# Quarter-array score products, an earlier weight subtraction and a shorter end of the expert stage

**Profiler page.** One profiled execution on the slowest core, in us unless ns is written; L12 is line 12 of the kernel. 1 busy time (PEld: TensorE's weight loads), 2 busy tenths in 40 slices (PEclk: granted clock), 3 DMA queues, 4 the chain that ended last, 5 costly groups with the idle time before them and its releaser, 6 DMA issues.

```text
span 607.6 us, 13326 instructions
## 1 busy us (share of the span) xinstructions
PE 525.6 (87%) x3849; PEld 497.2 (82%) x3849; DVE 388.7 (64%) x1109; ACT 350.7 (58%) x738; POOL 286.1 (47%) x415
## 2 busy tenths in 40 slices
PE   3878999999999750086999999999999999999990
PEld 3767998988988530075999999999999999999990
DVE  3468899888899888991433345545464646466563
ACT  3456888887888412034555555575757565656751
POOL 0132544543544200605544444466776777563654
PEclk9979999997999955567999999999999999999995
DMA  8241055146152110111000000011111111000000
GB/s 232 61 120 55 15 149 161 43 120 161 30 131 71 35 35 2 12 13 29 19 20 20 15 20 21 20 29 33 37 38 37 33 32 37 28 29 10 32 32 35
DMA packets 48974, 31.14 MB, mean 51 GB/s; under 512 B 14251, under 2 KB 46582, under 8 KB 48918
## 3 DMA queue, kind: packets, MB, share of 16 engines
q1 hardware_dynamic: 43974, 20.87, 13.5%
q0 software_dynamic: 4224, 8.75, 5.2%
q10 hardware_dynamic: 720, 0.82, 0.5%
HBM read 21.73 MB, written 8.69 MB: 50 GB/s over the span
## 4 chain that ended last, share of the span: by engine, by line
PE 51%; POOL 3%; issue 3%; DVE 2%; DMA 1%; ACT 0%; POOLq 0%; DVEq 0%
PE ps L1434 25%; PE ps L1452 17%; PE ps L1442 8%; POOL out_dram L1401 1%; PE ps L1465 1%; DMA bias_parts<-blo 0%; POOL wo L1276 0%; DMA xs<-rows_dram,idx 0%; POOL we L1278 0%; POOL blo L1283 0%; POOL xs L1296 0%; POOL bhi L1281 0%; DVE Lc L1065 0%; POOL we L1275 0%; POOL wts L1290 0%
## 5 line engine op out<-in xcount | busy, mean ns | idle before, releaser
L1434 PE MATMUL ps<-wts,xh 128*128 x624 | 155.7, 333 | 1.0 <-issue 1.0
L1606 DVE TENSOR_TENSOR h<-ps,sg 128x684 f32<-128x684 f32 x78 | 67.9, 871 | 113.3 <-PE ps L1434 113.3
L1452 PE MATMUL ps<-w2s,hT 115*128 (+1 forms) x936 | 117.5, 275 | 1.0 <-DVE xs L1617 1.0
L1412 POOL TENSOR_TENSOR xl<-xT,xh 127x128 fp32r<-127x128 f32 x156 | 68.3, 459 | 102.1 <-ACT xh L1509 97.1
L1452 PEld LDWEIGHTS ps<-w2s,hT 115*128 115x128 f32 (+1 forms) x936 | 110.7, 191 | 1.4 <-issue 1.4
L1434 PEld LDWEIGHTS ps<-wts,xh 128*128 128x128 f32 x624 | 105.9, 192 | 1.4 <-issue 1.3
L1434 PE MATMUL ps<-wts,xl 128*128 x312 | 100.4, 322 | 0.0
L1520 ACT ACTIVATE sg<-ps 128x684 f32<-128x684 f32 x78 | 57.9, 742 | 68.6 <-PE ps L1434 68.3
L1528 ACT ACTIVATE hT<-ps 114x768 f32<-114x768 f32 x78 | 63.2, 810 | 56.9 <-PE ps L1442 56.0
L1617 DVE SCALAR_TENSOR_TENSOR xs<-ps,xs 128x128 f32 x156 | 54.3, 348 | 36.2 <-PE ps L1452 30.5
L1401 POOL DMA_INDIRECT out_dram<-xs,idx x64 | 63.0, 984 | 24.4 <-issue 18.1
(11 more groups left out here) (281 smaller groups left out, 878.9 us busy)
## 6 DMA issues: line engine op xcount, KB each, us to landing
xt<-_attn_hidden_states_dram SPq DMA_DIRECT2D x8, 512.0 KB, 6.0
xres<-_attn_hidden_states_dram SPq DMA_DIRECT2D x7, 512.0 KB, 5.3
rows_dram<-x1s SPq DMA_DIRECT2D x7, 512.0 KB, 3.7
w2s<-in_L_ffn_W_dram SPq DMA_DIRECT2D x8, 171.0 KB
st<-in_L_ffn_Wg_dram SPq DMA_DIRECT2D x8, 171.0 KB, 3.1
st<-in_L_ffn_W_dram SPq DMA_DIRECT2D x8, 171.0 KB, 3.6
stl<-in_L_ffn_Wg_dram SPq DMA_DIRECT2D x8, 171.0 KB, 3.5
stl<-in_L_ffn_W_dram SPq DMA_DIRECT2D x8, 171.0 KB, 4.1
```

The costliest lines, as they stand in the source:

```text
L1412: v.tensor_tensor(xl[0:D - 1, i % 2, u, :], xT[0:D - 1, bass.ds(off[u], P)], xh[0:D - 1, i % 2, u, :].bitcast(F32), ALU.subtract).then_inc ...
L1434: mm = pe.matmul(ps[:, 2 * w + u, 0:HF], a[:, t % 2, u, :], wflat[:, bass.ds(w1[u] + (b + w * HF), HF)], start=(k == 0), stop=(k == 2))
L1452: mm = pe.matmul(ps[:, 6 + u, 0:D], hT[0:n, t % 2, u, k, :], w2flat[0:n, bass.ds(w1[2 + u] + k * D, D)], start=(k == 0), stop=(k == 2))
L1606: v.tensor_tensor(h[:, t % 2, :, :], ps[:, 2:4, 0:HF], sg[:, :, :], ALU.mult).then_inc(s["h_done"], 1)
```

**Timings so far.**

| | before |
|---|---|
| median of three runs | 608.26 us (607.52 to 608.27) |
| the profiled execution | 609.42 us, span 607.6 us |
| PE / PEld busy | 525.6 (87%) / 497.2 (82%) us |
| DVE / ACT / POOL busy | 388.7 (64%) / 350.7 (58%) / 286.1 (47%) us |
| PE busy from 45 to 203 us (phase 1) | 154.2 of 158 us |
| PE busy from 285 to 590 us (experts) | 304.9 of 305 us |

**Reference program.**

```python
chunks = x.reshape(B, 16, 64, 128); Xh = rfft(chunks, axis=2)      # 33 frequencies
X_low, X_high = Xh[:, :, :4], Xh[:, :, 4:]
# on the low 4, real and imaginary part each: 16 heads of 64, 4 key heads, 64 rows per batch
scores = einsum('bhqd,bhkd->bhqk', q, kk) / 8                      # block-causal mask
o = softmax(scores) @ v @ ow.T
# on the high 29: causal convolution of 7 taps, gelu, product, gate
x = layernorm(x + irfft(alpha * A_low + (1 - alpha) * X_low, A_high))
dist = sqrt(|x|^2 + |centroid|^2 - 2 x centroid.T)                 # E = 8
w, sel = top_k(dist, 2); w = softmax(w)
for e in range(8):
    h = silu(x @ Wg[e] + bg[e]) * (x @ W1[e] + b1[e])              # 128 -> 342
    out += we[:, e] * (h @ W2[e] + b2[e])
x = layernorm(x + out)
```

**Patch.** Scores: QB no longer holds a block diagonal. Each head's product uses a quarter of the array, 64 rows by 64 columns: head 0 of a pair on partitions 0 to 63, head 1 on 64 to 127. There are 16 products per part instead of 8, QB needs no zeroing, and ScalarE writes it in two instructions of 128 partitions instead of four of 64. GpSimd: the three small operations for the squares of batch t - 1 move from the end of its step to behind the first weight subtraction of the next step. Experts: the last iteration handles one unit, without the padding unit; its down products go to another PSUM bank and do not wait for the accumulation before them; VectorE may do up to nine pieces of the layer norm per iteration instead of six, and starts on a tile one to two iterations earlier; the groups of 8 end 24 tiles before the end instead of 16; the steps at which rows are scaled and scattered are computed from the pieces' schedule.

```diff
@@ -29,6 +29,7 @@
 SETTLE = ITER - NT
 UPAD = 2 * ITER
 WE = 4 * HF
+NORMS = 3
 GATS = 4
 CT = 16
 NCH = NT // CT
@@ -206,7 +207,7 @@
         YR = sb("YR", [P, NC, HR])
         YI = sb("YI", [P, NC, HI])
         G = sb("G", [P, 2, TB, C])
-        QB = sb("QB", [P, 2, NHP, 2, LT])
+        QB = sb("QB", [P, 2, NHP, LT])
         kT = sb("kT", [P, NKV, 2, LT])
         VB = sb("VB", [P, 2, NKV, 2, HD])
         xln = sb("xln", [P, 2, LT])
@@ -339,7 +340,7 @@
                 pe.transpose(ps[0:P, i // 4, i % 4 * P:i % 4 * P + r], a, ident[0:r, 0:r]).then_inc(s["prep_mm"], 1)
 
             pe.wait_ge(s["prep_cp"], 10)
-            pe.wait_ge(s["prep_cst"], 4)
+            pe.wait_ge(s["prep_cst"], 3)
             pe.matmul(ps[:, 6, 0:E], ones[:, :], cT2[:, :], start=True, stop=True).then_inc(s["prep_mm"], 1)
             pe.wait_ge(s["prep_cp"], 11)
 
@@ -424,12 +425,14 @@
                 if X:
 
                     pe.wait_ge(s["k_ev"], t + 1)
-                    pe.wait_ge(s["q_ev"], 4 * (t + 1))
+                    pe.wait_ge(s["q_ev"], 2 * (t + 1))
                     for i in range(2):
                         pe.matmul(ps[:, 4 + i, :], mqb[:, :], mkb[:, :], start=True, stop=False)
                         for n in range(NHP):
-                            mm = pe.matmul(ps[:, 4 + i, n * LT:(n + 1) * LT], QB[:, i, n, :, :].rearrange("p a t -> p (a t)"),
-                                           kT[:, n // 2, i, :], start=False, stop=(n == NHP - 1))
+                            for h in range(2):
+                                q0 = h * HD
+                                mm = pe.matmul(ps[q0:q0 + HD, 4 + i, n * LT:(n + 1) * LT], QB[q0:q0 + HD, i, n, :],
+                                               kT[q0:q0 + HD, n // 2, i, :], start=False, stop=(n == NHP - 1))
                         mm.then_inc(s["s_done"], 1)
                 if T:
 
@@ -605,13 +608,11 @@
                     if Y:
                         act.wait_ge(s["s_done"], 2 * t)
                     else:
-                        act.wait_ge(s["prep_cst"], 4)
+                        act.wait_ge(s["prep_cst"], 3)
                     for r in range(2):
                         act.wait_ge(s["proj_done"], 4 * t + r + 1)
-                        for h in range(2):
-                            q0 = h * HD
-                            nc.scalar.activation(QB[q0:q0 + HD, :, 4 * r:4 * r + 4, h, :].rearrange("p i n t -> p n i t"),
-                                                 ps[q0:q0 + HD, 4 + r, :].rearrange("p (n i t) -> p n i t", n=4, i=2),
+                        nc.scalar.activation(QB[:, :, 4 * r:4 * r + 4, :].rearrange("p i n t -> p n i t"),
+                                                 ps[:, 4 + r, :].rearrange("p (n i t) -> p n i t", n=4, i=2),
                                                  ACT.Copy).then_inc(s["q_ev"], 1)
                     act.wait_ge(s["proj_done"], 4 * t + 3)
                     nc.scalar.activation(kT[:, :, :, :].rearrange("p k i t -> p (k i t)"), ps[:, 6, :], ACT.Copy).then_inc(s["k_ev"], 1)
@@ -712,7 +713,6 @@
             v = nc.vector
             v.memset(ones[:, :], 1.0).then_inc(s["prep_cst"], 1)
             v.memset(cT[:, E:C], 0.0).then_inc(s["ct_zero"], 1)
-            v.memset(QB[:, :, :, :, :], 0.0).then_inc(s["prep_cst"], 1)
             v.memset(VB[:, :, :, :, :], 0.0).then_inc(s["prep_cst"], 1)
             v.memset(G[:, :, :, :], 0.0).then_inc(s["prep_cst"], 1)
             v.memset(XL[:, :, :, :], 0.0).then_inc(s["prep_cst"], 1)
@@ -721,10 +721,10 @@
             v.tensor_copy(mqb[:, :], mq[0:NC, :]).then_inc(s["prep_cst"], 1)
             v.tensor_copy(mkb[:, :], mk[0:NC, :]).then_inc(s["prep_cst"], 1)
             dve.wait_ge(s["prep_al"], 2)
-            dve.wait_ge(s["prep_cst"], 7)
+            dve.wait_ge(s["prep_cst"], 6)
             dve.wait_ge(s["prep_cp"], 11)
             v.memset(VT[:, :, :, :], 0.0).then_inc(s["prep_cst"], 1)
-            dve.wait_ge(s["prep_cst"], 8)
+            dve.wait_ge(s["prep_cst"], 7)
 
             def conv(t, i, first, taps):
 
@@ -941,11 +941,21 @@
             v.memset(c15[:, :], 1.5).then_inc(s["c15_done"], 1)
             pool.wait_ge(s["c15_done"], 1)
 
+            def squares(t):
+
+                pool.wait_ge(s["rstd_done"], t)
+                v.tensor_tensor(ya[:, :], y0[:, :], y0[:, :], ALU.mult).then_inc(s["newton"], 1)
+                v.tensor_tensor(yb[:, :], mv[:, :, 1], c128[:, :], ALU.mult).then_inc(s["newton"], 1)
+                pool.wait_ge(s["newton"], 8 * t)
+                v.tensor_tensor(sq[:, bass.ds((t - 1) * TB, TB)], ya[:, :], yb[:, :], ALU.mult).then_inc(s["sq_done"], 1)
+
             def step(t, X, Y, T):
                 if X:
 
                     pool.wait_ge(s["w_in"], 64 * (t + 1))
                     v.tensor_tensor(st[:, 0:2 * HF], st[:, 0:2 * HF], stl[:, :], ALU.subtract).then_inc(s["wsub_done"], 1)
+                    if T:
+                        squares(t - 1)
                     pool.wait_ge(s["whi_done"], t + 1)
                     e = bass.ds(t, 1)
                     v.tensor_tensor(wts[:, e, 2 * HF:4 * HF].rearrange("p a h -> p (a h)"), st[:, 0:2 * HF],
@@ -971,13 +981,9 @@
                     v.tensor_tensor(ya[:, :], mv[:, :, 0], y0[:, :], ALU.mult).then_inc(s["newton"], 1)
                     pool.wait_ge(s["newton"], 8 * (t - 1) + 6)
                     v.tensor_tensor(nmr[:, :], c0[:, :], ya[:, :], ALU.subtract).then_inc(s["rstd_done"], 1)
-                    pool.wait_ge(s["rstd_done"], t)
-                    v.tensor_tensor(ya[:, :], y0[:, :], y0[:, :], ALU.mult).then_inc(s["newton"], 1)
-                    v.tensor_tensor(yb[:, :], mv[:, :, 1], c128[:, :], ALU.mult).then_inc(s["newton"], 1)
-                    pool.wait_ge(s["newton"], 8 * t)
-                    v.tensor_tensor(sq[:, bass.ds((t - 1) * TB, TB)], ya[:, :], yb[:, :], ALU.mult).then_inc(s["sq_done"], 1)
 
             def tail():
+                squares(B - 1)
                 pool.wait_ge(s["last_rstd"], 1)
                 pool.wait_ge(s["sq_done"], B - 1)
                 v.tensor_tensor(ya[:, :], yl[:, :], yl[:, :], ALU.mult).then_inc(s["last_root"], 1)
@@ -1339,7 +1345,7 @@
 
     groups, k = [], 0
     while k < NT:
-        n = 8 if k < NT - 16 else 4 if k < NT - 4 else 2
+        n = 8 if k < NT - 24 else 4 if k < NT - 4 else 2
         groups.append((k, n))
         k += n
     return groups
@@ -1351,9 +1357,9 @@
         g[k] for k in ("ps", "cr", "ident", "idx", "steptab", "rows_dram", "out", "wts", "xs", "gat", "placed", "block"))
     out_rows = out.rearrange("b s d -> (b s) d")
     GAHEAD, TAHEAD = 4, 2
-    DONE = SETTLE + 3
     groups = finish_groups()
     group_of = [b for b, (_, n) in enumerate(groups) for _ in range(n)]
+    out_by = norm_steps(groups)
     with ExitStack() as ctx:
         def sb(name, shape, dt=F32):
             return ctx.enter_context(nc.sbuf_tensor(name, shape, dt))
@@ -1388,6 +1394,13 @@
 
         LAST = ITER + 1
 
+        def units(t):
+            return min(2, UNITS - 2 * t)
+
+        def low(t):
+
+            return 6 if t < ITER - 1 else 2
+
         @block.gpsimd
         def _(pool):
             v = nc.gpsimd
@@ -1407,14 +1420,14 @@
                     off = offsets(mybir.EngineType.Pool, i, 0, [XTOP] * 2)
                     if i == 0:
                         pool.wait_ge(s["prep"], 3)
-                    for u in range(2):
+                    for u in range(units(i)):
                         pool.wait_ge(s["xh_done"], 2 * i + u + 1)
                         v.tensor_tensor(xl[0:D - 1, i % 2, u, :], xT[0:D - 1, bass.ds(off[u], P)],
                                         xh[0:D - 1, i % 2, u, :].bitcast(F32), ALU.subtract).then_inc(s["xl_done"], 1)
                 if GATS <= t + GAHEAD < NT:
                     gather(t + GAHEAD)
                 for n in range(1 if t + GAHEAD < NT else 2):
-                    if sent < NT and normed_by(groups, group_of, sent, DONE) < t:
+                    if sent < NT and out_by[group_of[sent]] + 1 < t:
                         scatter(sent)
                         sent += 1
             for k in range(sent, NT):
@@ -1425,7 +1438,7 @@
         def _(pe):
             def up(t, w, w1):
 
-                for u in range(2):
+                for u in range(units(t)):
                     if w == 0:
                         pe.wait_ge(s["xh_done"], 2 * t + u + 1)
                     for k, (a, b) in enumerate(((xh, 0), (xh, 2 * HF), (xl, 0))):
@@ -1437,19 +1450,19 @@
 
             def turn(t):
 
-                for u in range(2):
+                for u in range(units(t)):
                     for k in range(3):
                         mm = pe.transpose(ps[0:HG, 4 + u, k * P:(k + 1) * P], h[:, t % 2, u, k * HG:(k + 1) * HG], ident)
                 return mm
 
             def down(t, w1):
 
-                if t:
+                if 0 < t < ITER - 1:
                     pe.wait_ge(s["acc_done"], 2 * t)
```

(80 more changed lines are left out.)

**After the run.** Change in run time: -1.2%.

The kernel takes 600.25 us (median of four runs, 599.73 to 602.22) beside 607.89 us (607.15 to 608.27) before: a ratio of 0.9882 with a 95% interval of 0.9857 to 0.9907, so 5.6 to 8.7 us less. The profiled execution took 602.22 us, its span is 600.2 us. The forecast was 600.1 us.

What follows compares the result with a forecast made beforehand. The prediction took TensorE to bound phase 1, busy 21.66 of 21.80 us a step. From 608.3 us it subtracted 4.5 for phase 1 and 3.7 for the expert stage's end: 600.1 us, range 594.5 to 605.0.

Steps and rivals of the forecast that it cites:

- both of its terms, 4.5 and 3.7 us: Savings subtracted from 608.3 us: 4.5 in phase 1 over eight steps, 3.7 at the end of the expert stage.
- the scores would cost less, by 0.6 us a half: Phase 1 scores: 32 quarter-array products replace 16 instructions taking 2.00 us a half, saving 0.6 us, 1.2 a step.
- 0.6 us of each step would stay, 4 to 5 us over eight steps: Phase 1: of 1.2 us saved a step, perhaps 0.6 stays, as the softmax chain runs through VectorE and GpSimd.
- the even share: Phase 1: the same saving, perhaps 0.6 us, in each of eight steps, 4 to 5 us together.
- moving the squares is off the path: GpSimd in phase 1: moving the squares frees 0.6 us at most, off the path.
- routing and the body of the experts stay: Routing and the body of the expert stage, where TensorE has no gaps, stay as they are.
- the end gives 3.7 us: End of the experts: one unit less saves TensorE about 3 us, scatters start earlier, the end comes 3.7 us earlier.
- The way to the other side: Scores: 64x64 products neither overlap nor get cheaper, costing 4 us more per step, about 636 us; slower given 0.08.
- The estimate from the half-clock weight loads: Scores: a load of 64x64 width comes every 0.08 us at half clock, 0.04 at full clock.

Runs made afterwards that it cites:

- four-eviction kernel: The kernel after the change with the queries written by four instructions of 64 partitions instead of two of 128, the 64x64 products kept: 601.45 us, ratio 0.9954.

**Why the prediction was right.**

The main cause of the outcome: the 64x64 score products take 1.15 us a half instead of 2.00, worth 3.7 us of phase 1 (172.60 us with the scores alone undone, 168.93 us with the whole change and no drop of the clock); the shorter end of the expert stage gives 1.6 to 2.3 us more. That makes 5.3 to 6.0 us, where the medians measured 7.6 (interval 5.6 to 8.7) and a second measurement of both kernels 6.9 (605.97 and 599.04). The profile before also had the longer of the two clock drops (a step longer by 2.9 us, beside 2.0 after), which no part of the change is known to have shortened. Whether the first scores start earlier cannot be read: their start scatters from 24.6 to 27.8 us over the profiles. The direction and the order of size of the forecast, 8.2 us, are earned; that 600.1 lies within 0.2 us of the measured 600.25 is luck, since both of its terms, 4.5 and 3.7 us, were larger than what the traces show for them.

- That the scores would cost less, by 0.6 us a half: the right direction, and the size was 0.85. The prediction left open whether the two quarters overlap. They do: with the same 32 instructions ordered so that one quarter is used at a time, a half took 1.90 us.
- That 0.6 us of each step would stay, 4 to 5 us over eight steps, because the softmax chain runs through VectorE and GpSimd: the sum is near (3.7) and the distribution was wrong. The first step gained 1.5 to 1.8 us and the second 1.2, a steady step 0.18. The step of the argument that failed is the even share. In a steady step VectorE, now earlier, is held on one operation of the convolution (a tap) until GpSimd's 1.64 us subtraction ends: 1.66 us instead of 0.82, where the tap alone takes 0.64. With this tap put behind both score parts, nothing else changed, the steady step was 20.81 us and the kernel 595.88 us, beside 604.86 of before. In the second step the subtraction had ended when the scores began (at 49.32 us, the scores at 49.31), so the gain stayed. In the first step, 1.1 to 1.2 us of the gain go with the clock: TensorE idled earlier and had its full clock back earlier, so that the next transform took 2.5 or 2.6 instead of 3.6 us. That the earlier idling moved the clock is read from the windows and was not changed by itself.
- That moving the squares is off the path: right. With the move alone undone phase 1 took 168.97 us instead of 168.93, a steady step 21.64 us beside 21.62 to 21.65. It is off the path only because two holds trade places: with the move the first tap is held less (0.91 instead of 1.73 us) and the later one longer (1.66 instead of 1.10).
- That routing and the body of the experts stay: right, 76.42 and 76.43 us up to the first up product, and no gap of TensorE from 300 to 560 us in either.
- That the end gives 3.7 us, because TensorE saves about 3 us and GpSimd's scatters start earlier: wrong by half, mis-sized. TensorE did save 2.8 us: counted from the end of the last full iteration's up products its last instruction ended at 10.7 us before and at 7.9 after. But VectorE's last accumulation came only 0.3 us sooner (10.9 and 10.5 us): it starts at 588.23 us although the down products were done at 585.56, since ten small operations, about 0.2 us apart, stand before it. After it come three more to the factors of one group and the whole row of the last, up to 592.35. GpSimd, whose scatters ran one behind the other at the end before, now waits 1.1 us for the last scaled rows. With the end alone changed, the time from the last full up products to the end of the span fell from 24.5 to 22.75 us; with everything 22.5.
- The way to the other side (products that neither overlap nor get cheaper, about 636 us) did not come: with one quarter used at a time the 64-column products run at 0.059 us each, half of the 0.12 that it assumed, and the half stays at 1.90 us. The estimate from the half-clock weight loads, 0.04 us at full clock, was below that pace; the row it names shows 0.28 us for two loads and not the length of one, so it does not give this spacing by itself. The Trainium skill, page TensorE: Matmul & The Clock Gate, section LDWEIGHTS (loading the stationary operand), gives a load time that goes by the columns and not the rows of the weights; for 64 columns that makes an estimate of 53 ns. The 0.059 us of this run lies near it.

What stays open: the single times scatter by more than the parts of the change are worth. The four-eviction kernel came out at 0.9954 of before although, but for a DMA wait of 0.62 us in the third, its steps are those of the kernel after; and in several profiles (before, after, the end alone, one quarter at a time) one step of phase 1 was 1.4 to 2.9 us longer with the clock at 1.2 GHz for part of it. What places that drop was not tested: before the change TensorE was busy up to it, after the change it had idled 1.2 us just before.

**What to carry to other kernels.**

Two products of 64 rows and 64 columns in opposite quarters of the array run side by side if they alternate in the instruction stream; grouped by quarter they cost what the padded product did. Before crediting an engine's saving to the step, follow what the next engine does with its earlier start: here it ran into GpSimd's subtraction, and putting one operation behind another, on top of the new products, was worth more per steady step (0.83 us) than the products had been (0.18). It was not run without them. At the end of a kernel, count the row of dependent small operations before counting the large ones.

**What the runs showed of the hardware.**

- Float32 products of 64x64 with 64 moving columns: 0.036 us per instruction when quarters alternate (1.15 us for 32), 0.059 in one quarter (1.90 us), 0.12 for 128x128 weights with 64 moving columns (2.00 us for 16), all at 2.4 GHz.
- A VectorE operation with SBUF inputs that starts while a GpSimd subtraction on SBUF runs waits for its end: one of 416 columns ended 0.45 us after GpSimd in every such step of before and after (alone 0.64 us, held up to 1.68), one of 448 columns 0.25 us after it (alone 0.45, held up to 1.74). One that reads PSUM does not wait (0.69 us in both cases).
- The clock fell to 1.2 GHz once while TensorE was busy in every window, as the windows of the kernel before show: 2.00 of 2.00 us busy up to the fall, and 0.50 from 142 to 148 us.

```profile
138.00:140.00 2.00, 2.00 (x17) 1.77 (x17) 1.97 (x4) 2.00 (x5) 0.80 (x1) 1.00 0.00 0
140.00:142.00 2.00, 2.00 (x14) 1.71 (x14) 1.75 (x4) 1.68 (x3) 1.60 (x1) 0.84 0.66 184
142.00:144.00 2.00, 2.00 (x12) 2.00 (x12) 0.95 (x2) 0.41 (x1) 0.03 (x1) 0.50 0.98 249
```
